# A vision tower on eight cores: another order of bank openings and products, and two C loads instead of four

### Which function is being tuned?

```python
h = patches @ tok_W.T + tok_b ; h = concat([cls, h]) + pos_embedding ; h = concat([cls_tok, h])
h = h + attn(layernorm(h))          # two Mamba passes, forward and flipped
h = h + ffn(layernorm(h))           # three experts, one chosen for each image
# one Mamba pass, of 384 channels and 16 states:
dtx, Bm, Cm = split(u @ xproj_w.T)
dt = softplus(dtx @ dt_w.T + dt_b)
dA, dBu = exp(dt * A), dt * Bm * u
h_t = dA_t * h_t-1 + dBu_t ; y_t = sum over states of h_t * C_t
y = (y + u * Dp) * silu(z)
```

### Which lines change?

Three things change. The banks of `Y` are swapped (`Y[0]` from bank 6 to bank 1, `Y[2]` from 1 to 6), and the opening products move with that: `Y[0]` is opened at step 1 with no wait for the copied weight, and `Y[2]`, with that wait, at step 5, where before `Y[2]` was opened at step 1 and `Y[0]` at step 2. The product with the rows comes ahead of the patches' products. The rows of C are read back by two DMAs that write 128 partitions each.

```diff
-        Y = [P[6][:, 0:STOK], P[7][:, 0:STOK], P[1][:, 0:STOK]]
+        Y = [P[1][:, 0:STOK], P[7][:, 0:STOK], P[6][:, 0:STOK]]
...
             for jh in range(2):
-                for h in range(2):
-                    first = h * 2 * Q + jh * Q
-                    rows_c = c_rows[first:first + Q].rearrange("j (o t) -> o j t", o=1).broadcast_to([64, Q, STOK])
-                    sp.dma_start(c_all[64 * h:64 * h + 64, jh].rearrange("p j q l -> p j (q l)"), rows_c)\
-                        .then_inc(s[f"ld_c{jh}"], 16)
+                rows_c = c_rows.rearrange("(h x j) (o t) -> x h o j t", h=2, x=2, o=1)[jh].broadcast_to([2, 64, Q, STOK])
+                sp.dma_start(c_all[:, jh].rearrange("p j q l -> p j (q l)"), rows_c).then_inc(s[f"ld_c{jh}"], 16)
...
+            pe.wait_ge(ld["rows"], 16)
+            mm(P[0][0:TOK, 0:DIM], lhsT=rows_s[:, DIM:], rhs=rows_s[:, 0:DIM], start=True, stop=False)
             for k in range(PK):
...
                 last = mm(P[0][0:TOK, 0:DIM], lhsT=xw_s[:, k, 0:TOK], rhs=xw_s[:, k, TOK:],
-                          start=(k == 0), stop=(k == PK - 1))
-                if k == PK // 2 - 1:
-                    pe.wait_ge(ld["rows"], 16)
-                    mm(P[0][0:TOK, 0:DIM], lhsT=rows_s[:, DIM:], rhs=rows_s[:, 0:DIM], start=False, stop=False)
+                          start=False, stop=(k == PK - 1))
...
                     pe.wait_ge(s["a_made"], 3)
                     pe.wait_ge(s["diagD_made"], CHUNKS)
-                    open_y(2)
-                if n == 2:
-                    pe.wait_ge(s["wf_made"], 2)
                     open_y(0)
...
+                if n == 5:
+                    pe.wait_ge(s["wf_made"], 2)
+                    open_y(2)
```

More of the change, by code:

```diff
@@ L749, in times_c_last @@
             def times_c_last():
-                dve.wait_ge(s["ld_c1"], 32)
+                dve.wait_ge(s["ld_c1"], 16)
                 dve.wait_ge(s["half_made"], 2)
@@ L895, in times_c @@
                 jh = PIECES[n][1]
-                pool.wait_ge(s[f"ld_c{jh}"], 32)
+                pool.wait_ge(s[f"ld_c{jh}"], 16)
                 pool.wait_ge(s["h_made"], n + 1)
```

### What did one profiled run look like?

The page is one execution under the profiler, slowest core; times in us unless marked ns, Lnnn a source line. Parts: engine busy times, 40 slices in busy tenths (PEclk is TensorE's granted clock), DMA queues, the critical chain, the costliest instruction groups (busy, mean ns, idle before and its releaser), DMA issues.

```text
span 63.3 us, 1837 instructions; the slowest of 8 cores (61.1 to 63.3 us)
## 1 busy us (share of the span) xinstructions
PE 54.6 (86%) x747; PEld 37.9 (60%) x747; DVE 35.8 (57%) x79; ACT 32.5 (51%) x96; POOL 24.4 (39%) x37
## 2 busy tenths in 40 slices
PE   4999686899999889899999939994999699999910
PEld 1325341669758557576867816783954279999700
DVE  1000033134934898999879984979657445854410
ACT  1600008248598989959999897000012915990000
POOL 4000000073032069999987988499300008000000
PEclk9999999999999999999999999999999999999998
DMA  0798899999721154469998600000000000000000
GB/s 0 141 256 146 251 290 190 233 237 306 224 105 46 42 178 174 99 125 271 335 280 311 239 8 0 10 0 5 0 10 0 0 0 0 10 0 0 10 8 29
DMA packets 2532, 7.23 MB, mean 114 GB/s; under 512 B 479, under 2 KB 1264, under 8 KB 2268
## 3 DMA queue, kind: packets, MB, share of 16 engines
q1 hardware_dynamic: 2474, 7.07, 41.6%
q10 hardware_dynamic: 50, 0.04, 0.5%
HBM read 6.89 MB, written 0.07 MB: 110 GB/s over the span
## 4 chain that ended last, share of the span: by engine, by line
PE 51%; DVE 15%; DMA 11%; ACT 6%; POOL 5%; issue 5%; SPq 1%; DVEq 0%; ACTq 0%; POOLq 0%
DMA xw_s<-in_xw 11%; PE W L343 8%; DVE hb L736 7%; PE W L502 6%; POOL hb L898 4%; PE P L355 4%; PE W L269 3%; PE W L472 2%; PE P L326 2%; PE W L260 2%; PE P L269 2%; PE P L360 2%; ACT a L614 2%; PE P L472 2%; PE P L431 2%
## 5 line engine op out<-in xcount | busy, mean ns | idle before, releaser
L736 DVE TENSOR_TENSOR_SCAN hb<-a,W 128x608 f32<-128x608 f32 x11 | 15.2, 1411 | 2.2 <-ACT a L614 1.2
L898 POOL TENSOR_TENSOR hb<-hb,c_all 128x608 f32<-128x608 f32 x11 | 14.9, 1369 | 2.4 <-DVE hb L736 2.1
L614 ACT ACTIVATE a<-dt_both,Aneg 128x148 f32<-128x148 f32 x32 | 10.2, 409 | 0.3 <-DVE hb L736 0.3
L343 PE MATMUL W<-diagB,duT 38*64 38x152 f32 x192 | 8.9, 301 | 0.5 <-issue 0.3
L540 ACT ACTIVATE rstd<-mv,eps 76x1 f32<-76x1 f32 x3 | 0.9, 294 | 16.2 <-DVE mv L658 16.2
L343 PEld LDWEIGHTS W<-diagB,duT 38*64 38x64 f32 x192 | 5.7, 132 | 4.4 <-issue 4.2
L355 PE MATMUL P<-hb,fold 128*64 128x152 f32 x80 | 6.6, 298 | 1.0 <-issue 1.0
L221 PE MATMUL P<-zeros 128*128 128x512 bf16 x18 | 6.3, 506 | 0.9 <-POOL zeros L862 0.9
L874 POOL TENSOR_SCALAR diagD<-cst,s 128x128 f32<-128x128 f32 x3 | 1.8, 604 | 11.8 <-DMA s<-in_small 11.8
L657 DVE BATCH_NORM_STATS2 st<-P 76x6 f32<-76x192 f32 x2 | 0.7, 362 | 8.5 <-PE P L231 7.9
L355 PEld LDWEIGHTS P<-hb,fold 128*64 128x64 f32 x80 | 4.9, 136 | 1.0 <-issue 1.0
(11 more groups left out here) (133 smaller groups left out, 87.3 us busy)
## 6 DMA issues: line engine op xcount, KB each, us to landing
w_s<-in_w SPq DMA_DIRECT2D x1, 1728.0 KB, 11.3
w_s<-in_w SPq DMA_DIRECT2D x1, 1152.0 KB, 13.4
c_all<-c_rows SPq DMA_DIRECT2D x4, 152.0 KB, 3.3
wmin_s<-in_w_min SPq DMA_DIRECT2D x1, 576.0 KB, 9.5
w_s<-in_w SPq DMA_DIRECT2D x1, 576.0 KB, 5.8
fuse_s<-in_w_fuse SPq DMA_DIRECT2D x1, 432.0 KB, 10.2
xw_s<-in_xw SPq DMA_DIRECT2D x1, 402.0 KB, 4.3
win_s<-in_w_in SPq DMA_DIRECT2D x1, 289.5 KB, 7.5
```

Of the source, the lines that this page charges most:

```text
L343: last = mm(halves[64 * h:64 * h + 64, i, d], lhsT=duT[64 * i:64 * i + LEN, c, d, 64 * hh:64 * hh + 64], rhs=diagB[64 * i:64 * i + LEN, jh ...
L614: last = A(a[:, n % AB, :, j, 1:], src, ACT.Exp, scale=Aneg[:, col:col + 1])
L736: V.tensor_tensor_scan(flat(hb[:, n % HB]), flat(a[:, n % AB]), in_piece(n), 0.0, ALU.mult, ALU.add)\
L898: G.tensor_tensor(hb[:, n % HB], hb[:, n % HB], c_all[:, jh].rearrange("p j q l -> p q j l"), ALU.mult)\
```

### What were the times without the change?

| what | value |
|---|---|
| time, median of 3 runs | 71.86 us (72.57, 71.86, 65.27) |
| the profiled execution: its own time | 65.27 us |
| the profiled execution: span of its slowest core | 63.3 us (eight cores: 61.1 to 63.3) |
| PE busy | 54.6 us, 86% of the span |
| DVE busy | 35.8 us, 57% |
| ACT busy | 32.5 us, 51% |
| POOL busy | 24.4 us, 39% |
| on the chain that ended last | PE 51%, DVE 15%, DMA 11%, ACT 6%, POOL 5% |

### Did it help?

The edit cost 22.2% of the run time.

The changed kernel takes 80.61 us (median of 12 runs, 79.18 to 81.84), the kernel before 65.76 us (median of 14 runs): it is slower, by a ratio of 1.222 (95% interval 1.214 to 1.230). The runs of the kernel before lie in two groups, here 64.9 to 65.9 and 71.2 to 72.6 us, and the ratio is taken within the lower one. The 14 runs include the three whose median was 71.86 us.

What follows compares the result with a forecast made beforehand. The scans were taken as bound by VectorE, and by TensorE where it feeds a piece late. The moved opening gave about -0.3 us, the C loads and row product 0: 71.5 us against 71.86, range 64.7 to 72.7.

Steps and rivals of the forecast that it cites:

- The C loads, priced at 0 us with 1.7 us of slack: Reading C back before GpSimd's first multiply at 26.1 us: two larger loads land by about 24.4 and 25.7, costing 0 us.
- The way in which it could end slower: Broadcast loads of C take some 3 us longer, GpSimd starts late, scans stall behind six buffers: 1.5 us or more, about 73.4.
- The moved opening of a bank, -0.3 us (0 to -0.45): TensorE before the scan at 32.01: piece starts 0.46 us sooner, closing 0.45 of a 0.56 us gap; later scans may lose it.
- The product with the rows first, 0 us: TensorE before the second patches' DMA: the product fills a 0.57 us wait, 0 us if the rows have landed.

### Why was the prediction wrong?

**What made the kernel slower.** The source of each new C load has 2 as its outermost dimension (two halves, each broadcast to 64 partitions), and such a load ran on 2 of the core's 16 DMA engines: a DMA share (mean busy share of the 16) of 0.13 and 51 to 54 GB/s, against 0.62 to 0.68 and 180 to 251 GB/s with the four loads of before. With the four loads put back and the rest of the change kept, the kernel took 65.85 us, 1.005 of the kernel before (0.997 to 1.012); with the two loads alone in the kernel before it took 77.8 and 78.3 us, against 64.7 without them on the same chip. With 128 as the outermost dimension, bytes and number of loads unchanged, the share was 0.72 and the time 66.3 us (one execution); with 4 the share was 0.25. The Trainium skill, DMA: Bandwidth & Descriptors, section "Why a DMA increments its semaphore by 16 and not by 1", states that a DMA is given the largest number of engines, up to 16, that divides the slowest dimension other than 1 on both of its sides; the measured shares of 0.13 with 2 outermost, 0.25 with 4 and 0.72 with 128 agree with it.

**How two loads of 304 KB cost 15 us.** On the slowest core of the kernel before, GpSimd began to multiply by C at 26.1 us; on that of the changed kernel it could begin at 31.5 us, and with the second half of C at 40.8. The step in time dt, which ScalarE needs on all partitions for the decays from the fifth piece of the scan on, is loaded by two transfers issued behind the C loads on the same queue. It was there at 41.2 us, where it had been by 28.65, and on all eight cores of the changed kernel it came 0.33 to 0.57 us after the second C load. VectorE made four scans and then stood for 13.15 us, until the decays of the fifth were made. The second C load was slower than the first, too: by the trace's record of each DMA packet, the 128 packets of the first took 7.5 us and the 128 of the second 9.5, with the loads of dt and of the feed-forward weights under way. So the late stage starts 12.5 us later (41.18 against 28.65, when ScalarE takes up the decays from that transfer). The last VectorE operation is 15.2 us later (75.50 against 60.33); the other 2.6 us arise after 41 us. TensorE had no work from 29.0 to 34.3 us; its granted clock fell at 32.9 us to 0.50, its level of 1.2 GHz, and a group of 16 products into a piece took 1.29 us where it had taken 0.75. How much of the 2.6 us the clock makes was not isolated, and neither was which of the two late transfers alone would have cost how much, since they came together.

**The C loads, priced at 0 us with 1.7 us of slack: the step that failed.** The prediction took the 3.0 to 3.4 us in which each of the four loads landed for about that of the two, as if only their number and size had changed. Number and size did not matter: two loads of the same size with 128 outermost were not slow. The shape did: the source changed from `[64, ...]` to `[2, 64, ...]`, which can be read in the diff, and no row that the prediction drew on has a load of that shape. The term of 0 us measured about 15 (80.61 us with the two loads, 65.85 with the four), and 13 to 14 with the two loads alone. The slack of 1.7 us did not hold for the whole chip either: it was read from the slowest core, where GpSimd had other work until 26.0 us, and on four other cores of the kernel before GpSimd already waited 0.29 to 0.68 us for C.

**The way in which it could end slower** began rightly, with larger loads that come too late for GpSimd, but loads some 3 us longer and 73.4 us were far too small, and the step after it was another. It had the scans stall for want of a free buffer of the six; they stopped after the fourth, with two buffers still unused, for want of decays. It left out that the transfers of dt queue behind the C loads on the same engines, and that ScalarE needs them.

**The moved opening of a bank, -0.3 us (0 to -0.45).** The prediction had the opening product out of the way of one piece, a gap before a scan nearly closed, and part or all of that given back at later scans. This is what happened: with this part of the change and the old loads the gap of 0.56 us before the sixth scan was gone on all cores (on one, 0.28 us of it came back before the fifth), and the time was given back before the tenth, where a gap of 0.26 to 1.46 us stood on all 8 cores, against 0.17 to 1.16 us on 3 of 8 before. From the start of the first scan to the end of the last it is 17.8 to 19.1 us over the cores (middle 18.3), against 17.9 to 19.2 before (middle 17.9). The tenth scan starts 0.12 us after TensorE ends its piece, and that piece is begun 12.25 us after the first scan at the earliest, against 12.34 before. So no gain, one end of the predicted 0 to -0.45, was what came, and the -0.3 in the sum was too much: 1.005 (0.997 to 1.012) of the kernel before was measured. Why that piece comes up to 1.2 us later still, on 6 of 8 cores and before on 3, was not tried; these are two executions.

**The product with the rows first, 0 us.** The prediction had it fill time in which TensorE waits for the patches anyway. It starts at 5.26 us, behind products on zeros, and TensorE still waits for the last part of the patches, until 7.79 us, as it did before until 8.34. The kernel with the four loads put back, which has this part too, is at 1.005.

**The range** was made wide for the two groups of times of the kernel before, 65 and 72 us, and not for a slower load: its upper end, 72.7, lay 7.9 us under the measured 80.61. The base was off too, 71.86 us from three runs where 14 runs have a median of 65.76.

### What carries over to other kernels?

When two DMAs are merged into one, look at the outermost dimension of both sides as they are written afterwards: merging "two halves, each broadcast" puts a 2 in front, and the load then ran here on two of sixteen DMA engines. A DMA share that stays at a few sixteenths (here 0.13 and 0.25) while one large load is in flight was the sign of it. Price a slow load not only by who reads it, but by what is issued behind it: here the chain of waits named the small transfer behind (17% of the span), and not the load that was at fault.

### What did the runs show of the hardware?

The rate didn't double with the number of engines: 49 to 54 GB/s on 2 and 83 to 90 GB/s on 4. Work queued behind the loads on 2 engines was slow at its issue, too: the two transfers of dt took 4.60 us to issue on the slowest core and 1.41 to 3.73 on the others, against 1.11 to 1.23 in the kernel before and 1.15 to 1.25 behind loads on 4 engines. And TensorE came out of the wait at half its clock: it was granted at 1.0 until 32.9 us, when TensorE had had no work for 3.9 us, and at 0.50 from there to 53.4 us, which takes in the first 12 us after the wait for the transfers of dt.
